# Residual block loads moved between batches of layer two, and the first input piece taken ahead of the second

## The diff under test

In layer two `load_x1` issues one block instead of four, and the calls move: the loads for group 0 go from ahead of the first copy of the norms to batches 19 to 22 of group 0; those for group 1 from the end of group 0 to its batches 28 to 31; those of later groups from the end of the group before to its batches 20, 22, 24 and 26. At the start the second adjacency block is loaded ahead of the third input piece, VectorE compares piece 0 ahead of adding the halves of piece 1, and TensorE multiplies piece 0 ahead of averaging piece 1; the mean of piece 2 goes behind the first eight products with the adjacency.

```diff
--- before.py
+++ after.py
@@ -222,8 +222,8 @@
             load_xt(0)
             load_adj(0, 0)
             load_xt(1)
+            load_adj(0, 1)
             load_xt(2)
-            load_adj(0, 1)
             load_xt(3)
             load_adj(0, 2)
             for c in range(XTS, NB):
@@ -379,11 +379,10 @@
                 act.wait_ge(nrow_in, 16 * (g + 1))
                 nc.scalar.activation(norm_ps(q), nrow[:], ACT.Copy).then_inc(nrow_ready, 1)
 
-            def load_x1(g, q):
-                for k in range(P // SQ):
-                    act.dma_start(xg[k * SQ:(k + 1) * SQ, q, :, :].rearrange("p t d -> p (t d)")
-                                  .rearrange("p (f c i) -> p f c i", f=KD, i=SQ),
-                                  x1_blocks[g, k]).then_inc(x1_in, 16)
+            def load_x1(g, q, k):
+                act.dma_start(xg[k * SQ:(k + 1) * SQ, q, :, :].rearrange("p t d -> p (t d)")
+                              .rearrange("p (f c i) -> p f c i", f=KD, i=SQ),
+                              x1_blocks[g, k]).then_inc(x1_in, 16)
 
             group1(0, 0, chain=False)
             group1(1, 1, first_chain=True)
@@ -393,8 +392,6 @@
             group1(G - 2, 0)
             load_norms(0)
             group1(G - 1, 1, last=True)
-            act.wait_ge(x1_stored, 16 * (G - 1))
-            load_x1(0, 0)
             act.wait_ge(acc_free, 2 + G - 1)
             copy_norms(0, 0)
             act.wait_ge(nrow_ready, 1)
@@ -424,6 +421,12 @@
                         if b == 25:
                             act.wait_ge(hlo_stored, 16 * (G - 1))
                             load_degrees(0)
+                        if b in (19, 20, 21, 22):
+                            act.wait_ge(x1_stored, 16 * (G - 1))
+                            load_x1(0, 0, b - 19)
+                        if b in (28, 29, 30, 31):
+                            act.wait_ge(x1_stored, 16 * G)
+                            load_x1(1, 1, b - 28)
                     else:
                         if b == 12:
                             act.wait_ge(acc_free, 2 + G + g)
@@ -436,12 +439,9 @@
                         if norms > 1:
                             act.wait_ge(nrow_ready, g + 2)
                             load_norms(g + 2)
-                if norms > 0:
-                    if first:
-                        act.wait_ge(x1_stored, 16 * G)
-                    else:
+                    if not first and norms > 0 and b in (20, 22, 24, 26):
                         act.wait_ge(out_stored, 16 * g)
-                    load_x1(g + 1, 1 - q)
+                        load_x1(g + 1, 1 - q, (b - 20) // 2)
 
             group2(0, 0, first=True)
             group2(1, 1)
@@ -481,10 +481,10 @@
                                         hi[:, b % PARTS, :].bitcast(F32), ALU.subtract).then_inc(lo_ready, 1)
 
             add_halves(0)
+            make_binary(0)
             add_halves(1)
-            make_binary(0)
+            make_binary(1)
             add_halves(2)
-            make_binary(1)
 
             def split1(g, b):
                 k = g * NB + b
@@ -756,10 +756,9 @@
 
             pe.wait_ge(consts, 3)
             means(0)
-            means(1)
             pe.wait_ge(sign_ready, 1)
             products(0)
-            means(2)
+            means(1)
             pe.wait_ge(consts, 5)
 
             def batch1(g, b, q):
@@ -774,6 +773,8 @@
                         at = j * GW + t * P
                         mm(acc1(q, t, 0, D + 2), hi[:, b % PARTS, at:at + P], xw[:, JB * b + j, :],
                            start=b == 0 and j == 0, stop=False, skip_group_check=True)
+                if k == 0:
+                    means(2)
                 if k < NB - 3:
                     means(k + 3)
                 pe.wait_ge(lo_ready, k + 1)
```

## The program it belongs to

```python
def _L0_gnn_ref(x, support, weight):      # layer one
    bw = sign(weight)
    ba = maximum(sign(x), 0.0)
    return relu(support @ (ba @ bw.T))

def _L1_gnn_ref(cur, incidence_m):        # layer two
    head = (incidence_m > 0).astype(incidence_m.dtype)
    head = head / maximum(sqrt(sum(head * head, axis=-1, keepdims=True)), EPS)
    inc = incidence_m + head
    return (inc @ cur) / sum(inc, axis=-1, keepdims=True)

h = maximum(_layernorm(x), 0.0)
x = x + _L0_gnn_ref(h, adj, weight)
h = maximum(_layernorm(x), 0.0)
x = x + _L1_gnn_ref(h, adj)
```

## Baseline

| what | value |
|---|---|
| median of three runs | 2435.69 us |
| the profiled execution's own time | 2436.13 us |
| its span in the trace | 2434.4 us |
| TensorE matmul busy | 2412.9 us (99%) |
| VectorE busy | 2277.6 us (94%) |
| ScalarE busy | 1487.2 us (61%) |
| GpSimd busy | 1231.8 us (51%) |
| DMA, mean | 249 GB/s |

### Its profile

One profiled execution on the slowest core, in us unless ns is written; L12 is line 12 of the kernel. 1 busy time (PEld: TensorE's weight loads), 2 busy tenths in 40 slices (PEclk: granted clock), 3 DMA queues, 4 the chain that ended last, 5 costly groups with the idle time before them and its releaser, 6 DMA issues.

```text
span 2434.4 us, 40051 instructions
## 1 busy us (share of the span) xinstructions
PE 2412.9 (99%) x14608; PEld 2165.5 (89%) x14608; DVE 2277.6 (94%) x3683; ACT 1487.2 (61%) x1571; POOL 1231.8 (51%) x524
## 2 busy tenths in 40 slices
PE   8999999999999999899999999999999999999999
PEld 8999999999999999888888888888888888888887
DVE  8999999999999999899999999999999999999997
ACT  7899999999999999744444344344334334334433
POOL 0000000000000000088998898889888888888987
PEclk9999999999999999999999999999999999999999
DMA  8888888888988988887767667676666666767663
GB/s 297 313 298 302 298 300 297 301 299 300 301 300 300 300 300 302 294 289 219 229 215 216 201 216 217 199 223 213 212 208 212 216 203 215 217 199 219 210 203 104
DMA packets 259029, 605.89 MB, mean 249 GB/s; under 512 B 85264, under 2 KB 117392, under 8 KB 258832
## 3 DMA queue, kind: packets, MB, share of 16 engines
q1 hardware_dynamic: 152064, 545.33, 67.9%
q10 hardware_dynamic: 106768, 58.01, 8.5%
HBM read 578.55 MB, written 24.71 MB: 248 GB/s over the span
## 4 chain that ended last, share of the span: by engine, by line
PE 97%; ACT 1%; DVE 1%; ACTq 1%; issue 0%; DMA 0%; POOL 0%; SPq 0%; DVEq 0%
PE ps L831 38%; PE ps L775 20%; PE ps L783 19%; PE ps L837 19%; PE ps L752 1%; PE ps L744 1%; ACT hi_ring L279 1%; ACTq L384 0%; ACT inc_ring L284 0%; DMA x_group<-x_t 0%; DVE ps L642 0%; DVE inc_ring L648 0%; POOL lo_ring L267 0%; ACT h_group L307 0%; PE ps L789 0%
## 5 line engine op out<-in xcount | busy, mean ns | idle before, releaser
L267 POOL TENSOR_TENSOR lo_ring<-inc_ring,hi_ring 128x1024 fp32r<-128x1024 f32 x512 | 1230.5, 2409 | 1189.2 <-ACT hi_ring L407 1175.2
L407 ACT ACTIVATE hi_ring<-inc_ring 128x1024 fp32r<-128x1024 f32 x512 | 542.3, 1062 | 837.3 <-DVE inc_ring L648 542.9
L831 PE MATMUL ps<-hi_ring,h_high 128*128 128x512 f32 x2044 | 796.3, 390 | 9.5 <-ACT hi_ring L407 9.5
L831 PE MATMUL ps<-hi_ring,xw_and_ones 128*128 128x512 f32 x2044 | 795.9, 389 | 0.0
L648 DVE TENSOR_TENSOR inc_ring<-adj_ring,ps 128x512 f32<-128x512 f32 x1024 | 657.0, 683 | 74.3 <-POOL lo_ring L267 71.2
L480 DVE TENSOR_TENSOR lo_ring<-adj_ring,hi_ring 128x1024 fp32r<-128x1024 f32 x512 | 623.0, 1219 | 49.2 <-ACT hi_ring L279 47.8
L642 DVE SCALAR_TENSOR_TENSOR ps<-adj_ring,ps 128x512 f32<-128x512 f32 x1024 | 658.8, 689 | 8.0 <-ACT ps L380 7.6
L775 PE MATMUL ps<-xw_and_ones,hi_ring 128*128 128x258 f32 x4096 | 580.5, 284 | 0.0
L783 PE MATMUL ps<-xw_and_ones,lo_ring 128*128 128x258 f32 x4096 | 578.5, 283 | 0.0
L279 ACT ACTIVATE hi_ring<-adj_ring 128x1024 fp32r<-128x1024 f32 x512 | 537.9, 1054 | 66.3 <-PE ps L783 55.3
L837 PE MATMUL ps<-lo_ring,h_high 128*128 128x512 f32 x2044 | 546.5, 389 | 0.3 <-POOL lo_ring L267 0.3
(11 more groups left out here) (74 smaller groups left out, 322.8 us busy)
## 6 DMA issues: line engine op xcount, KB each, us to landing
adj_ring<-adj_packed SPq DMA_DIRECT2D x1024, 512.0 KB, 4.4
x_group<-x_t SPq DMA_DIRECT2D x32, 256.0 KB, 3.9
x_group<-x ACTq DMA_DIRECT2D x16, 512.0 KB, 8.9
x_scratch<-x_group ACTq DMA_DIRECT2D x16, 512.0 KB, 6.1
x_group<-x_scratch ACTq DMA_DIRECT2D x64, 128.0 KB, 6.1
hlo_scratch<-h_lo ACTq DMA_DIRECT2D x15, 512.0 KB, 5.4
out<-x_group ACTq DMA_DIRECT2D x15, 512.0 KB, 5.5
xw_and_ones<-hlo_scratch ACTq DMA_DIRECT2D x7, 1024.0 KB, 11.2
```

The costliest lines, as they stand in the source:

```text
L267: nc.gpsimd.tensor_tensor(lo[:, s, :], inc[:, s % INCS, :], hi[:, s, :].bitcast(F32), ALU.subtract).then_inc(lo_ready, 1)
L407: nc.scalar.activation(hi[:, b % PARTS, :], inc[:, b % INCS, :], ACT.Copy).then_inc(hi_ready, 1)
L831: mm(acc2_t(q, f), part[:, JB * b + j, at:at + P], hi[:, b % PARTS, j * GW:(j + 1) * GW], start=b == 0 and j == 0 and part is hhi, stop=Fa ...
```

## A guess before measuring

The prediction took TensorE to bound the kernel, busy 2412.9 us of a 2434.4 us span, so only its waits could shrink. It summed 2435.7 - 7.6 (change of layer) - 1.1 (start) = 2427.0 us, range 2425.2 to 2429.5.

## Measured

New time over old: 0.9977, so close to no change.

The changed kernel takes 2429.59 us (median of 10 runs, 2428.99 to 2429.82), where the kernel before took 2434.98 us (10 runs, 2434.39 to 2436.57) in the same comparison: 5.39 us less, ratio 0.9977 with a 95% interval of 0.9968 to 0.9985. The forecast was a gain of 8.7 us and a range of 2425.2 to 2429.5 us: the direction holds, the gain is 62% of the forecast, and the time lies 0.09 us above the range's upper end. The profiled execution took 2429.76 us, its span is 2428.0 us.

A forecast was written before the change was run, and what follows sets the result against it.

The forecast's parts named there:

- slow first matmuls: Layer two's beginning, behind the long wait: TensorE's slower matmuls cost nothing, as TensorE waited again afterwards, 0.32 us for a remainder.
- The start: Kernel start: first products, no longer waiting behind piece 1's mean, run some 2 us earlier; 1.1 us of gain counted.
- the first term: Change of layer: with four residual loads moved, VectorE starts 7.62 us earlier and everything behind moves along, gaining 7.6 us.
- The loads between batches of later groups: Layer two's later groups: about 1.4 us per load fits a 2.7 us batch in which ScalarE splits for 1.06 us.
- The stated way to lose: Loads in four consecutive batches each block 3.6 us; ScalarE falls behind, two such runs give back 10 us: 2437 us.

## Looking back

### Why the prediction was right in direction and too high in size

**What made the kernel faster.** At the change of layer, ScalarE issued four residual loads ahead of the first copy of the norms and the first split of layer two, and its queue took them only around 1028 us, while layer one had ended at 1023.7 us. Moving these four loads alone, with nothing else changed, took 6.05 us off (2428.84 against 2434.89 us) and cut TensorE's wait there from 9.5 to 1.8 us. With the copy put ahead of the loads, which stayed ahead of the splits, the gain was 2.98 us: whatever ScalarE has behind the loads is held, the copy and the splits alike. This is the main cause of the measured gain, as forecast.

**Its size: 7.6 us forecast, 6.05 us measured.** The forecast took VectorE's wait for the copy, 7.62 us, from one trace and counted it in full, because in that trace TensorE waited once more behind its slow first matmuls (0.32 us for a remainder), so that these cost nothing. A second trace of the unchanged kernel shows that this doesn't hold in each execution: VectorE's wait was 6.58 us, TensorE's slow matmuls lasted longer, no wait followed them, and the third remainder products of layer two started only 0.08 us earlier than in the first trace. VectorE's wait in one trace is therefore no measure of the gain. From layer one's last matmul to those remainder products it was 19.12 and 18.89 us in the two traces of the unchanged kernel and 11.41 us with the four loads moved, so this step is worth 7.5 to 7.7 us in the traces. Why the medians show 6.05 us isn't explained by a run; both traced executions of the unchanged kernel (2436.13 and 2435.69 us) took longer than its median of 2434.9 us. The interval of the measured gain, 3.7 to 8.3 us, holds 7.6 us, so the miss of this term is itself not clear of noise.

**The start: 1.1 us gain forecast, a loss measured.** This is the step that failed, in its sign. The forecast reasoned that the first products would no longer wait for piece 1 and could run about 2 us earlier, with the store of their result behind ScalarE's second split, and counted 1.1 us. Piece 0 was indeed handled ahead of piece 1: its products started at 7.07 instead of 8.56 us, and the store at 9.33 instead of 9.79 us. But the order of before had used the wait: the mean of piece 1 covered VectorE's comparison of piece 0, and the mean of piece 2 covered that of piece 1. In the new order TensorE stands still 0.87 us for each comparison, 1.74 us in place of 1.37 us for piece 1. Measured in one trace each, from the first mean:

| stretch | before | after |
|---|---|---|
| first mean to the first products with an adjacency block | 6.35 us | 5.81 us |
| from there to those of the second batch | 3.53 us | 5.21 us |
| sum | 9.88 us | 11.02 us |

So 0.54 us is won ahead of the first block. Behind it 1.68 us is lost: the means between the rounded and the remainder products take 1.95 us instead of 0.52 us, because that of piece 2 was moved there (0.85 us) and that of piece 3 waits 0.59 us for its halves (three more traces of the old start have a wait there too, 0.22 to 0.60 us); and the two sets of eight products take 0.12 and 0.14 us more at the lower pace. The forecast counted what left the front of the queue and didn't add what arrived behind it.

More traces bear this out. With the start alone changed, the stretch from the first mean to the second batch was 11.18 us; with the old start, three more traces gave 9.92 us (only the four loads moved), 9.93 us (the unchanged kernel again) and 10.29 us (the copy ahead of the loads). With the mean of piece 1 put back ahead of the first products, in a kernel otherwise the same, it fell from 11.38 to 10.14 us. With only the wait for piece 3 taken away it didn't fall, as the work moved into that time ran at the low pace.

So standing still is only part of the loss, and its share differs from trace to trace. In this stretch TensorE stood still 2.33 us in the changed kernel and 1.37 us in the first trace of the unchanged one, which is most of the difference between the two. But with the copy ahead of the loads and the old start it stood still 2.37 us, as long as in the changed kernel, and took 0.73 us less all the same (10.29 against 11.02 us): its first eight products took 1.19 us in the timeline, those of the changed kernel 2.07 us. That part is pace. The run with the mean put back suggests that the new waits are what delays the full pace; no run held the pace fixed.

From the second batch on nothing is made up in layer one: to its last matmul it is 1009.07 or 1009.08 us in all eight traces. In device time the start costs less than in the traces, and not clear of noise: 0.79 us with it alone (2435.68 against 2434.89 us, an interval that also holds no change), and 0.75 us between the full change and the loads of group 0 alone (2429.59 and 2428.84 us, in two comparisons).

**The sum.** -6.05 + 0.79 = -5.26 us; measured -5.39 us. The forecast was -7.6 - 1.1 = -8.7 us. Of the 3.3 us missing, 1.55 us is the size of the first term and about 1.9 us the start, which together overshoot by 0.1 us. Sums of medians this close are no proof: each gain has an interval of some 2 us to either side.

**What held.** The loads between batches of later groups cost nothing that can be seen: moving group 0's alone plus the start accounts for the measured gain. A small gain is possible: with the later loads left at the group ends, the trace has two waits of TensorE's weight loads for a remainder soon after them, 0.38 and 0.33 us, that the changed kernel's doesn't have. The forecast had said that those loads never stopped TensorE, and in the trace it read they didn't. In the changed kernel the loads took 0.63 to 1.35 us each in batches 19 to 22 of the first group and 0.56 to 0.61 us in its batches 28 to 31, where the forecast counted 1.4 us:

```profile
1079.97 1.35 ACTq L383 DMA_DIRECT2D x_group<-x_scratch  x1
...
1100.59 0.58 ACTq L383 DMA_DIRECT2D x_group<-x_scratch  x1
```

The stated way to lose, 3.6 us of blocking for each load, didn't occur after the change, and TensorE shows no wait for a split beyond the one of 1.8 us. That the slow first matmuls cost nothing held in the two traces compared first: before and after, TensorE waited once more for a remainder (0.32 and 0.17 us), and the span moved by 6.4 us like that wait's place (1042.84 to 1036.50 us, 6.34 us). It didn't hold in the second trace of the unchanged kernel, nor is there such a wait with the start alone changed or with the copy ahead of the loads.

### What to carry to other kernels

When one engine both issues DMAs and feeds the critical engine, look for issues that stand ahead of a hand-over between phases; here it took 12 us until ScalarE's queue had taken four of them, and in a steady stretch with spare buffers they took 0.56 to 1.35 us each and cost nothing that could be seen. Before work is taken "as early as possible" in an in-order engine, list what each instruction covers: handling piece 0 wholly ahead of piece 1 puts the round trip to the other engine into the chain once for each piece. Size a gain of a few microseconds on a long kernel from two or more traces, not from one execution's wait, and see in each whether a later wait still absorbs what the critical engine loses.

### What was not expected of the hardware

**An issue can be held for microseconds.** A single 128 KB load was held 6.45 us in the second trace of the kernel before. Where the loads began, it mattered little: begun at 1016.60, 1016.75, 1018.24 (the start alone changed) and 1020.05 us (the copy first), the four were all taken at 1028.6, 1027.7, 1029.0 and 1028.2 us. The window view of the second trace of before (us, busy us and instructions by engine, granted clock, DMA share, GB/s) shows the DMA engines full up to 1024 us:

```profile
1016.00:1020.00 4.00, 4.00 (x35) 4.00 (x35) 4.00 (x6) 2.91 (x4) 0.00 (x0) 1.00 1.04 396
1020.00:1024.00 4.00, 4.00 (x38) 3.96 (x36) 1.72 (x4) 0.00 (x0) 0.00 (x0) 1.00 1.09 362
```

From 1024 to 1028 us, when the last two loads were held for 3.77 us, the share was 0.68. That the loads wait for earlier transfers fits this, but no run took those transfers away, and the cause stays open. The Trainium skill, page "DMA: Bandwidth & Descriptors", section "Issuing engines are not separate DMA queues", says that DMAs from different engines run on the same 16 DMA engines and interleave, and that the sequencer's time to initiate one is usually small relative to the DMA. The first part fits a share of 1.04 to 1.09 while SyncE and ScalarE both had transfers on the way; as to the second, issuing was not small here: it took 6.45 us for a load whose like took 0.58 us in a quieter stretch.

**The same wait, two clocks.** Behind the same 1.82 us wait at the change of layer TensorE's granted clock fell to half in the full change and not with the loads of group 0 alone. Window view of the full change, then of the other:

```profile
1029.00:1032.00 3.00, 3.00 (x8) 2.08 (x8) 2.80 (x5) 1.06 (x1) 2.34 (x2) 0.53 0.52 180
```

```profile
1029.00:1032.00 3.00, 2.90 (x12) 2.17 (x12) 2.80 (x6) 0.61 (x1) 2.36 (x2) 1.00 0.56 175
```

A granted clock of 0.53 is about the lower of the two levels, 1.2 of 2.4 GHz. It cost nothing, as TensorE waited for a remainder behind it in both: from layer one's last matmul to the third remainder products it is 11.40 us with the fall and 11.41 us without. The Trainium skill, page "TensorE: Matmul & The Clock Gate", section "Part 1: The HAM clock gate (the "warmup" mystery)", says that how many matmuls run slow varies from run to run of the same kernel. The two traces of the unchanged kernel agree: behind waits of 9.53 and 8.50 us the products were back at 0.40 us or less by 1036.55 us in the one, at 1037.87 us still at 0.63 us in the other. In the first 15 us the granted clock of the profile reads 1.00 throughout, though eight products took 1.72 us there and 0.94 us later, so the pace at the start is to be read from durations.
